# Routing weights and one inverse root on GpSimd, and split products placed in pairs, in a two-layer kernel

**Trace summary.** One profiled execution on the slowest core, in us unless ns is written; L12 is line 12 of the kernel. 1 busy time (PEld: TensorE's weight loads), 2 busy tenths in 40 slices (PEclk: granted clock), 3 DMA queues, 4 the chain that ended last, 5 costly groups with the idle time before them and its releaser, 6 DMA issues. The chain is left out here.

```text
span 308.4 us, 7541 instructions; the slowest of 8 cores (304.0 to 308.4 us)
## 1 busy us (share of the span) xinstructions
PE 278.5 (90%) x2836; PEld 228.9 (74%) x2836; DVE 182.8 (59%) x441; ACT 136.5 (44%) x325; POOL 128.4 (42%) x202
## 2 busy tenths in 40 slices
PE   6899899999988688979999997989959979999995
PEld 5434474558866577869888887868858969899994
DVE  4463676677657967623443363755954574667563
ACT  2434826358683211185224131464837442646340
POOL 7339747653747333416830005632312242423320
PEclk9999989999999979989999999899979999999999
DMA  6920000000000000000000005650000000000000
GB/s 157 327 100 0 3 1 0 3 0 3 2 0 2 0 2 3 3 2 3 2 2 2 0 3 192 231 191 2 2 0 4 0 0 2 19 2 3 0 2 17
DMA packets 3074, 9.95 MB, mean 32 GB/s; under 512 B 224, under 2 KB 1760, under 8 KB 2784
## 3 DMA queue, kind: packets, MB, share of 16 engines
q1 hardware_dynamic: 3040, 9.48, 9.4%
HBM read 9.22 MB, written 0.26 MB: 31 GB/s over the span
## 5 line engine op out<-in xcount | busy, mean ns | idle before, releaser
L1556 PE MATMUL bank<-experts,hid 128*128 128x128 f32 (+1 forms) x416 | 53.2, 294 | 6.6 <-DVE hid L1506 3.3
L1556 PEld LDWEIGHTS bank<-experts,hid 128*128 128x128 f32 (+1 forms) x416 | 48.8, 202 | 9.6 <-issue 8.2
L1556 PE MATMUL bank<-x_parts,F_parts 128*128 128x256 f32 (+1 forms) x270 | 52.3, 327 | 0.7 <-POOL F_parts L839 0.7
L1556 PEld LDWEIGHTS bank<-x_parts,F_parts 128*128 128x128 f32 x270 | 37.2, 190 | 6.9 <-issue 4.1
L1138 ACT ACTIVATE act<-bank 128x512 f32<-128x512 f32 x36 | 21.6, 613 | 24.3 <-PE bank L1556 23.9
L1556 PE MATMUL bank<-ra,bk 64*128 64x128 f32 (+1 forms) x292 | 23.0, 296 | 7.1 <-DVE A_layer L1236 4.5
L1556 PEld LDWEIGHTS bank<-ra,bk 64*128 64x128 f32 x292 | 19.9, 200 | 8.8 <-issue 7.4
L1506 DVE SCALAR_TENSOR_TENSOR hid<-act,bank 128x512 f32<-128x512 f32 x36 | 24.3, 680 | 1.9 <-ACT act L1138 1.7
L1124 ACT ACTIVATE bk<-bank,neg_max 128x128 f32<-128x128 f32 x64 | 17.4, 383 | 13.8 <-DVE neg_max L1488 13.8
L899 POOL CAST F_parts<-mix_chain 128x512 fp32r<-128x512 f32 x12 | 7.3, 611 | 37.9 <-issue 35.5
L939 ACT ACTIVATE xd_inv<-bank 128x512 f32<-128x512 f32 (+1 forms) x12 | 7.2, 597 | 33.7 <-PE bank L1556 33.7
(11 more groups left out here) (234 smaller groups left out, 584.9 us busy)
## 6 DMA issues: line engine op xcount, KB each, us to landing
experts<-in_W SPq DMA_DIRECT2D x3, 768.0 KB, 13.2
experts<-in_F SPq DMA_DIRECT2D x1, 2304.0 KB, 10.3
mix_chain<-in_F SPq DMA_DIRECT2D x1, 1024.0 KB, 7.6
pack_proj<-in_pack_proj SPq DMA_DIRECT2D x1, 804.0 KB, 9.4
xd_inv<-in_F SPq DMA_DIRECT2D x1, 768.0 KB, 6.8
x_tile<-in_x SPq DMA_DIRECT2D x2, 256.0 KB, 3.7
mix_chain<-in_F SPq DMA_DIRECT2D x1, 512.0 KB, 5.5
pack_mix<-in_pack_mix SPq DMA_DIRECT2D x1, 485.0 KB, 7.2
```

Source lines behind the costliest of these rows:

```text
L1556: return pe.matmul(dst, lhsT, rhs, start=start, stop=stop, skip_group_check=onto)
```

**Timings so far.**

| what | before |
|---|---|
| median of 3 runs | 309.64 us (308.61 to 310.4) |
| the profiled execution's own time | 310.59 us |
| its span on the slowest core | 308.4 us (all cores 304.0 to 308.4) |
| TensorE busy, share of the span | 278.5 us, 90% |
| VectorE busy | 182.8 us, 59% |
| ScalarE busy | 136.5 us, 44% |
| GpSimd busy | 128.4 us, 42% |
| TensorE busy in 100 to 125 us, granted clock | 20.98 us, 0.93 |
| TensorE busy in 225 to 240 us, granted clock | 13.02 us, 0.89 |

**Computes.**

```python
xn = layernorm(x)
x  = x + timemix(xn) + moe0(xn)        # layer 0: a linear recurrence, and 8 gated experts, top 2
xn = layernorm(x)
x  = x + window_attention(xn) + moe1(xn)   # layer 1: 16 heads, window 64; 8 experts, top 2, and a shared one

def layernorm(x):
    return (x - mean(x)) / sqrt(var(x) + 1e-5)

def moe1(x):
    gates, idx = top_k(x @ gate_w.T, 2)
    gates = softmax(gates)              # two values: 1/(1+e) and e/(1+e), e = exp(second - first)
    ...
    return shared + sum(expert_out * scattered_gates)
```

**Change tried.** The second half's inverse root (variance to the power -0.5, then one Newton step) and the routing weights of the second layer are computed on GpSimd. The weights are written with a tanh: half of 1/(1+e) is 0.25 * (1 - tanh(gap/2)); the other factor of a half belongs to the SiLU, which is computed as h * (1 + tanh(h/2)). VectorE keeps the comparison that makes the one-hot rows, now in the step `logit1`. ScalarE's square root and exponential for these steps are gone. In `schedule()`, a filler that ends on a split `hid` product takes the `gate` product of the same tile with it, and the next filler takes one less; the parts are made three products ahead, not two. The order in which VectorE waits for the cut diagonals is named after their order in the schedule.

```diff
+CUT_ORDER = [g for pairs in HEAD_PAIRS for pair in pairs for g in pair if g in FULL_GROUPS]
-AHEAD = 2
+AHEAD = 3
+    owed = 0
+
     def filler(n):
-        taken = []
-        while n:
+        nonlocal owed
+        taken, owed, n = [], max(owed - n, 0), max(n - owed, 0)
+        while n > 0:
             taken.append(fill.pop(0))
             n -= taken[-1][0] not in ("w_hi", "w_lo")
+            if n == 0 and taken[-1][0] == "hid" and taken[-1][1] >= SPLIT_FROM:
+                owed, n = 1, 1
         return taken
...
 (GpSimd)
+                if kind == "ln1_root" and arg[0] == 1:
+                    lo, hi = ENDS[1]
+                    var, r, t = rstd[:, lo:hi], root[:, lo:hi], root_sq[:, lo:hi]
+                    pool.wait_ge(*made("norm_var1", 2))
+                    pool.tensor_tensor(r, var, minus_half[:, lo:hi], ALU.pow).then_inc(*makes("root_step"))
+                    pool.wait_ge(*made("root_step", 1))
+                    pool.tensor_tensor(t, r, r, ALU.mult).then_inc(*makes("root_step"))
+                    pool.wait_ge(*made("root_step", 2))
+                    pool.tensor_tensor(t, t, var, ALU.mult).then_inc(*makes("root_step"))
+                    pool.wait_ge(*made("root_step", 3))
+                    pool.tensor_scalar(t, t, -0.5, 1.5, ALU.mult, ALU.add).then_inc(*makes("root_step"))
+                    pool.wait_ge(*made("root_step", 4))
+                    pool.tensor_tensor(var, r, t, ALU.mult).then_inc(*makes("norm_rstd1"))
+                if kind == "route1":
+                    p = arg[0]
+                    b0, b1 = own_chunks(p)
+                    nb, b = b1 - b0, slice(b0, b1)
+                    pool.wait_ge(*made("top_exp1", p + 1))
+                    for j, sign in enumerate((-1.0, 1.0)):
+                        ins = pool.tensor_scalar(top_w[:, j, b], top_exp[:, b], 0.25 * sign, 0.25, ALU.mult, ALU.add)
+                    ins.then_inc(*makes("top_w_step1"))
+                    pool.wait_ge(*made("top_w_step1", p + 1))
+                    pool.wait_ge(*made("hot_ready1", p + 1))
+                    for j in range(2):
+                        ins = pool.tensor_tensor(hot[:, j, b], hot[:, j, b], top_w[:, j, b].unsqueeze(2).broadcast_to([P, nb, NE]), ALU.mult)
+                    ins.then_inc(*makes("hot_step1"))
+                    pool.wait_ge(*made("hot_step1", p + 1))
+                    pool.tensor_tensor(comb[1][:, b], hot[:, 0, b], hot[:, 1, b], ALU.add).then_inc(*makes("comb_ready1"))
...
 (ScalarE)
-                    act.activation(top_exp[:, b0:b1], top_gap[:, b0:b1], ACT.Exp).then_inc(*makes("top_exp" + L))
+                    if L == "0":
+                        act.activation(top_exp[:, b0:b1], top_gap[:, b0:b1], ACT.Exp).then_inc(*makes("top_exp" + L))
+                    else:
+                        act.activation(top_exp[:, b0:b1], top_gap[:, b0:b1], ACT.Tanh, scale=0.5).then_inc(*makes("top_exp" + L))
...
-                if kind == "ln1_root":
+                if kind == "ln1_root" and arg[0] == 0:
...
 (VectorE)
-                dve.wait_ge(*made(f"norm_root{layer}", turn))
-                dve.reciprocal(rstd[:, lo:hi], rstd[:, lo:hi]).then_inc(*makes(f"norm_rstd{layer}"))
+                if layer == 0 or turn == 1:
+                    dve.wait_ge(*made(f"norm_root{layer}", turn))
+                    dve.reciprocal(rstd[:, lo:hi], rstd[:, lo:hi]).then_inc(*makes(f"norm_rstd{layer}"))
...
-                    dve.wait_ge(*made("diagonal_cut", list(FULL_GROUPS).index(g) + 1))
+                    dve.wait_ge(*made("diagonal_cut", CUT_ORDER.index(g) + 1))
...
-                if kind == "route1":
-                    route(1, arg[0], *own_chunks(arg[0]))
+                    p, b = arg[0], slice(*own_chunks(arg[0]))
+                    largest(f"logit1_{p}", 1, p, b.start, b.stop)
+                    dve.wait_ge(*made("top_ready1", 3 * p + 3))
+                    for j in range(2):
+                        ins = dve.tensor_tensor(hot[:, j, b], expert_no[:].unsqueeze(1).broadcast_to([P, b.stop - b.start, NE]),
+                                                top_atf[:, b, j:j + 1].broadcast_to([P, b.stop - b.start, NE]), ALU.is_equal)
+                    ins.then_inc(*makes("hot_ready1"))
```

More of the change, by code:

```diff
@@ L489, in build @@
         rstd = sb("rstd", [P, NC])
+        root, root_sq, minus_half = sb("root", [P, NFULL]), sb("root_sq", [P, NFULL]), sb("minus_half", [P, NFULL])
         decay = sb("decay", [P, NC * P])
@@ L786, in attention_constants @@
                     link(pool.tensor_copy(fold[0:WIN, cols(j, WIN)], ident[0:WIN, 0:WIN]))
+                link(pool.memset(minus_half[:], -0.5))
                 link(pool.memset(key_mask[:], 0.0))
@@ L1185, in largest, with route0 @@
                 dve.tensor_copy(top_atf[:, b], top_at[:, b]).then_inc(*makes("top_ready" + L))
-            def route(layer, p, b0, b1):
-                L, nb, b = str(layer), b1 - b0, slice(b0, b1)
+            def route0():
+                L, layer, p, nb, b = "0", 0, 0, NFULL, slice(0, NFULL)
                 dve.wait_ge(*made("top_exp" + L, p + 1))
@@ L1271, in step @@
                 if kind == "route0":
-                    route(0, 0, 0, NFULL)
+                    route0()
                 if kind == "logit1":
-                    largest(f"logit1_{arg[0]}", 1, arg[0], *own_chunks(arg[0]))
-                if kind == "route1":
-                    route(1, arg[0], *own_chunks(arg[0]))
+                    p, b = arg[0], slice(*own_chunks(arg[0]))
[5 more added lines that the diff above has]
+                    ins.then_inc(*makes("hot_ready1"))
                 if kind == "miu":
```

**Estimate beforehand.** TensorE was taken to bound the kernel, with holes made by other engines. From 309.6 us, 2.8 us for the second layer and 0.9 us for the first layer's pairs gave 305.9 us, 8 times in 10 between 303.0 and 308.8.

**Effect.** The edit saved 1.2% of the run time.

The changed kernel takes 305.85 us (median of 4 runs, 305.7 to 306.18) against 309.7 us before (4 runs): a ratio of 0.988, with a 95% interval of 0.985 to 0.991. Some runs fall into a slower state of the chip, as one of 325.39 us of the kernel with the root alone did, and such runs are left out of every time and ratio here.

A forecast was written before the change was run, and what follows sets the result against it.

The forecast's parts named there:

- the second layer: Second layer, routing weights and second root moved to GpSimd: all its terms together were forecast to save 2.8 us.
- The table loads are hidden: Second layer, ScalarE: two 1.28 us loads around the inverse root, the second ending at 220.46, before the needed maxima exist.
- TensorE's wait of 2.86 us ahead of 16 expert products at 225.78 us: Second layer: maxima about 1.1 us earlier and the reciprocal gone were to take 1.5 us off this hole.
- The clock behind that wait: Products at 225.78: lower clock (3.45 against 2.02 us, 1.4 us) may be spared; counted by half, 0.7 us.
- TensorE's second wait: Second layer, 1.67 us hole at 252.64: the second half's weights stand before it; 1.0 us of it counted as gain.
- Minus 0.4 us, in case VectorE waits for GpSimd's root: Second layer: GpSimd's F1 split between weights and root may make its five-step root hold VectorE; 0.4 us off the gain.
- Minus 0.9 us for placing the first layer's split products in pairs: First layer: the product after the 2.65 us wait at 108.74 now fills part of it; 0.9 us gain for all pairs.

**Why the prediction was right, and where it was not.**

**The total.** Forecast 305.9 us, measured 305.85 us (before 309.7 us). That the total fits so closely is luck. Two terms were mis-sized and their errors met: the second layer gave 5.5 us where 2.8 us were forecast, and the moved products of the first layer cost over 1 us where a gain of 0.9 us was forecast.

**The main cause.** The kernel is faster because VectorE no longer does the second layer's routing weights between a tanh's product and the row maxima of attention. With that one part alone (the inverse root and its two table loads left on ScalarE, the first layer untouched) the kernel took 305.05 us against 310.17 us, a ratio of 0.9831, and the second layer's stretch fell from 49.7 to 44.4 us; with the root moved too it took 304.71 us, and the stretch 44.2 us. About half of this is the end of an overlap with GpSimd: with that overlap alone taken away, and all the work left where it was, the kernel took 307.2 us against 309.84 us, and the stretch 46.7 us.

**The table loads are hidden: right.** The forecast was that ScalarE's two table loads of 1.28 us end before the maxima that it waits for. With both loads gone and the weights still on VectorE, the exponentials of attention started 6.59 us after the products that turn the probabilities; with both loads there, 6.60 us.

**TensorE's wait of 2.86 us ahead of 16 expert products at 225.78 us, forecast to lose 1.5 us: direction right, size wrong.** It fell by 2.67 us, to 0.19 us. The forecast counted the work taken off VectorE, the reciprocal, and maxima that come 1.1 us earlier. Counted from the products that turn the probabilities (215.22 us before, 216.26 us after), the maxima came 1.0 us earlier and the reciprocal gave 0.2 us; the other 1.5 us are two normalising instructions on VectorE, on 128x128, which fell from 2.08 to 0.59 us.

The forecast did not ask why these two took 2.08 us: they ran beside a split on GpSimd, a cast and a subtraction on 128x512 that make the rounded parts of the next expert's weights. With nothing changed but that the split waited for them, they took 0.60 us, the wait of TensorE was 1.40 us, and the kernel took 307.2 us against 309.84 us. In the changed kernel VectorE has done them (223.45 us) before the split's turn comes (224.09 us). So the weights' move pays twice: by the work, and by ending an overlap. The row was in the trace of the kernel before to be read: a time that is over three times that of the same work elsewhere asks for what ran beside it.

Part of the work was such a wait too. Of the kernel before, core 0, two of the weights' instructions on VectorE and the split before that one on GpSimd:

```profile
217.17 0.56 DVE L1196 TENSOR_TENSOR top_w<-top_w,top_exp 128x2 f32<-128x2 f32 x1
217.93 1.25 DVE L1205 TENSOR_TENSOR hot<-hot,top_w 128x16 f32<-128x16 f32 x2
```

```profile
217.10 0.61 POOL L899 CAST F_parts<-mix_chain 128x512 fp32r<-128x512 f32 x1 [3.35 <-issue]
217.79 1.27 POOL L901 TENSOR_TENSOR F_parts<-mix_chain,F_parts 128x512 fp32r<-128x512 f32 x1
```

The same instructions took 0.16 us (at 250.66 us of this kernel) and 0.26 us (at 245.64 us with the root alone moved) where no split ran. So an estimated 1.4 us of VectorE's 2.5 us from 216.77 to 219.31 us was waiting for GpSimd, which is more than the 1.0 us by which the maxima moved. Whether holding both splits back would have given most of the second layer's gain with no work moved stays open: no run held the first one.

The Trainium skill, "SBUF — State Buffer", section "Who interferes with whom", states that VectorE's second port pair is GpSimd's only one, that a `tensor_scalar` on VectorE can take it whole, and that whoever issues second is blocked until the other has finished. This trace agrees that VectorE stands until GpSimd has finished: the first normalising instruction ends at 223.74 us and the second at 225.09 us, each 0.08 us after the end of GpSimd's cast (223.66) and of its subtraction (225.00). The order of the recorded starts does not tell who waits: VectorE's stand 0.04 and 0.08 us ahead of GpSimd's (223.01 and 223.05, 223.66 and 223.74), and yet it was VectorE that waited.

**The clock behind that wait, counted by half (0.7 us): all of it came, 1.4 us.** The 16 products take 3.45 us behind the wait of 2.86 us, and 2.02 us behind one of 0.19 or 1.40 us on every core. In the changed kernel the granted clock of 225 to 240 us on core 0 is 1.00, the upper level of 2.4 GHz, where before it was 0.89, a mean of 2.4 and 1.2 GHz, and 0.57 over the products themselves (225.7 to 229.3 us).

**TensorE's second wait, ahead of the products at 252.64 us, forecast to lose 1.0 of 1.67 us: 1.3 us.** From one group of 16 products to the next, around the second half's routing, it takes 3.82 us (244.47 to 248.29) and took 5.13 us (247.51 to 252.64).

**Minus 0.4 us, in case VectorE waits for GpSimd's root: it did not.** The root is there 0.8 us before VectorE uses it. With 2.67, 1.43 and 1.31 us for the three gains the sum is 5.4 us, and the stretch shrank by 5.5 us.

**Minus 0.9 us for placing the first layer's split products in pairs: wrong in sign.** The step that failed is that the product after TensorE's wait of 2.65 us (108.74 us), in the levels of the second tile, would, moved ahead of it, fill it. The pairs alone, on the kernel before, gave 311.86 us against 310.17 us, ratio 1.004, with the levels up from 57.2 to 59.3 us. With the pairs left out of these levels only, the changed kernel took 301.98 us and the levels 56.4 us; so the pairs ahead of them, with the parts made one product earlier, gave about 2.1 us (ratio 0.9754 against 0.9822 with no pairs at all), and those in the levels cost about 3.9 us (305.85 less 301.98).

The wait was no free room. Its end hangs on VectorE's masked copies, and VectorE is busy but for 0.13 us in the 8 us ahead of them. In VectorE's order, the taking of the extra product now stands ahead of these copies and of the copy of the inverse: they come about 0.6 us later, and the wait grew to 3.23 us, with the extra product's 0.86 us (1.82 less 0.96) ahead of it and not in it. From the experts' products ahead of it (102.30 us before, 99.67 us after) to its end it is 6.44 us before and 8.17 us after, 1.7 us more. Of these, 0.6 us is the take; the other 1.1 us lies between the copy of the inverse and TensorE's next product, 1.76 us before and 2.89 us after. VectorE's timeline, before (core 0), has the inverse's copy at 106.98 and the masked copies behind it:

```profile
106.98 0.42 DVE L1380 COPY_PREDICATED xd_inv<-own_mask,bank 128x256 f32<-128x256 int32 x1
107.31 2.43 DVE L1236 COPY_PREDICATED A_layer<-level_mask,bank 128x512 f32<-128x512 int32 x2
```

and of the changed kernel (core 6), with the take of the extra product (104.35) ahead of them:

```profile
104.35 0.68 DVE L1448 TENSOR_TENSOR hid<-act,bank 128x512 f32<-128x512 f32 x1
104.95 0.42 DVE L1426 COPY_PREDICATED xd_inv<-own_mask,bank 128x256 f32<-128x256 int32 x1
105.28 2.42 DVE L1278 COPY_PREDICATED A_layer<-level_mask,bank 128x512 f32<-128x512 int32 x2
```

Before, TensorE went on at 108.74 us, after the first of the two masked copies; in the changed kernel at 107.84 us, only after the second (105.28 and 2.42 make 107.70). The rotation of PSUM banks (the eight parts of the memory that TensorE writes) says why: the list of steps gives each new product the next of eight banks, and with one product more ahead of level 4, the first pair of products of that level needs the bank that the last product of level 2 had used, where before it needed that product's neighbour. In the levels left without a filler the second product of the inverse then stands 0.70 us behind ScalarE, which the filler used to cover. So a pair costs in its own level and gives back little in the next. This reading of the copies and banks is from the traces and the plan of the banks; no run changed a bank alone.

**What to carry to other kernels.**

Before work is moved off an engine, look at each instruction ahead of the wait whose time is far above that of its like, and at what GpSimd does at that moment: one wait on GpSimd gave 2.6 us here (307.2 against 309.84 us), without moving anything. A wait of the busiest engine is room for a filler only if neither the filler nor the taking of its result on another engine stands, in program order, ahead of what ends the wait; follow the chain from the wait back through the in-order engines, and count the PSUM banks that the filler takes. A change of several parts is taken apart before it is kept: with the pairs left out of one stretch this change gives 301.98 us, and not 305.85 us.

**What the runs showed of the hardware.**

- VectorE's two `tensor_scalar` on 128x128 f32 take 0.60 us alone and 2.08 us beside GpSimd's cast and subtraction on 128x512, which stay at 0.61 and 1.26 us. Each of the two ends 0.08 us after one of GpSimd's. VectorE's `tensor_tensor` pair on 128x16, all in SBUF, took 1.25 us beside such a split (217.93 us in the kernel before) and 0.26 us where none ran (245.64 us with the root alone on GpSimd).
- A hole of 1.5 us on TensorE (the root alone moved) left the next 16 products at 2.02 us on seven of eight cores, and at 3.39 us on the eighth; one of 1.40 us left them at 2.02 us on all eight; one of 2.86 us made them 3.45 to 3.76 us on the eight cores of the kernel before. On core 0 the clock adds 1.4 us to the 1.34 us by which the hole itself was longer, together 2.8 us.
- GpSimd's power on 128x2 takes 0.72 us, a product on the same shape 0.20 us; the five steps of the root take 1.83 us (220.22 to 222.05).
